# Summing the products of four groups in a row instead of two, in a recommender tower of field-pair products

### What is the reference?

```python
# 32 embedding tables, 64 columns; batch 512; ids[:, f] picks a row of table f
e = stack([tbl_f[ids[:, f]] for f in range(32)], axis=1)      # 512 x 32 x 64
p, q = e[:, ids_x, :], e[:, ids_y, :]                         # all 496 pairs i < j
pw = einsum('bpi,pij->bpj', p, w)                             # w: 496 x 64 x 64
z = einsum('bpj,bpj->bp', pw, q)                              # 512 x 496
h = concatenate([z, dense_ctx], axis=1)                       # 512 x 512
h = maximum(h @ W_top1 + b_top1, 0)
h = maximum(h @ W_top2 + b_top2, 0)
y = h @ W_top3
```

### Which lines change?

The product ring gets eight group slots instead of four. Two batches (four groups) are reduced in a row after every fourth projection, and a group's product is now read at the earliest three projections after its own. The copy of a full bank to `z` moves one group later in ScalarE's program. After the loop the last two batches are reduced together; before, only the last one was.

```diff
-PRODUCT_RING = 4
+PRODUCT_RING = 8
+
+REDUCE_GROUPS = 4
+REDUCE_LAG = 3
...
                 for t in range(Z_TILES - 1):
-                    if g == 2 * (Z_TILE_STEPS * (t + 1) - 1) + 3:
+                    if g == 2 * Z_TILE_STEPS * (t + 1) - 1 + REDUCE_LAG:
                         copy_z(t)
...
                 project(g)
-                if g % 2 == 1 and g >= 3:
-                    reduce((g - 3) // 2)
+                end = g - REDUCE_LAG + 1
+                if end > 0 and end % REDUCE_GROUPS == 0:
+                    for batch in range((end - REDUCE_GROUPS) // 2, end // 2):
+                        reduce(batch)

             pe.wait_ge(mlp_lo_made, 2 + Z_TILES - 1)
             add_to_h1(0, range(Z_TILES - 1))
-            reduce(BATCHES - 1)
+            for batch in range((N_GROUPS - REDUCE_GROUPS) // 2, BATCHES):
+                reduce(batch)
             add_to_h1(1, range(Z_TILES - 1))
```

### What did one profiled run look like?

The page is one execution under the profiler, slowest core; times in us unless marked ns, Lnnn a source line. Parts: engine busy times, 40 slices in busy tenths (PEclk is TensorE's granted clock), DMA queues, the critical chain, the costliest instruction groups (busy, mean ns, idle before and its releaser), DMA issues.

```text
span 236.3 us, 4189 instructions
## 1 busy us (share of the span) xinstructions
PE 221.6 (94%) x1516; PEld 111.4 (47%) x1516; DVE 185.9 (79%) x188; ACT 66.2 (28%) x110; POOL 142.5 (60%) x141
## 2 busy tenths in 40 slices
PE   7995996898997999999999999999999999999995
PEld 7942433343442444444444445544445444555782
DVE  0898409488995989899999989899889989984632
ACT  2106306225404312333062050180202064300221
POOL 3777777777777777777778848888223022950000
PEclk9999599799997999999999999999999999999999
DMA  5933412122381332222224212222100000000000
GB/s 156 394 124 84 136 35 67 32 68 67 103 306 34 72 72 69 72 71 68 73 67 108 67 34 57 60 61 68 44 0 3 0 3 0 0 4 0 3 0 0
DMA packets 10117, 15.84 MB, mean 67 GB/s; under 512 B 2913, under 2 KB 3041, under 8 KB 9970
## 3 DMA queue, kind: packets, MB, share of 16 engines
q1 hardware_dynamic: 5938, 10.86, 14.6%
q0 software_dynamic: 3584, 3.68, 7.6%
q10 hardware_dynamic: 576, 1.05, 1.5%
HBM read 15.57 MB, written 0.00 MB: 66 GB/s over the span
## 4 chain that ended last, share of the span: by engine, by line
PE 56%; POOL 21%; issue 11%; DVE 7%; DMA 3%; ACT 1%; DVEq 0%; POOLq 0%
PE projected L597 28%; POOL rows L344 21%; PE z_sum L616 18%; PE projected L628 6%; DVE product L492 5%; PE turned L562 2%; DMA ids_sb<-in_ids 2%; DMA rows<-in_tbl,ids_sb 2%; PE turned L628 1%; DVE e_lo L474 1%; PE z_sum L682 1%; DVE w_lo L464 1%; ACT w_hi L366 0%; ACT w_raw L438 0%; DVE y L547 0%
## 5 line engine op out<-in xcount | busy, mean ns | idle before, releaser
L492 DVE TENSOR_TENSOR product<-projected,factors 128x1024 f32<-128x1024 f32 x124 | 145.8, 1216 | 29.7 <-ACT factors L377 15.4
L344 POOL DMA_INDIRECT rows<-in_tbl,ids_sb x112 | 112.6, 1005 | 36.0 <-issue 32.2
L616 PE MATMUL z_sum<-product,selector 128*32 128x512 f32 x496 | 67.8, 619 | 2.9 <-DVE product L492 2.4
L597 PE MATMUL projected<-e_hi,w_hi 64*128 64x512 f32 x248 | 57.8, 461 | 5.9 <-DVE e_lo L474 5.6
L597 PEld LDWEIGHTS projected<-e_hi,w_hi 64*128 64x128 f32 x248 | 24.1, 188 | 58.9 <-issue 49.8
L597 PE MATMUL projected<-e_lo,w_hi 64*128 64x512 f32 x248 | 50.4, 398 | 0.0
L597 PE MATMUL projected<-e_hi,w_lo 64*128 64x512 f32 x248 | 50.3, 398 | 0.0
L377 ACT ACTIVATE factors<-turned 128x512 f32<-128x512 f32 x15 | 9.0, 598 | 94.9 <-PE turned L562 85.7
L328 POOL TENSOR_TENSOR w_lo<-w_raw,w_hi 128x512 fp32r<-128x512 f32 x13 | 17.2, 1331 | 23.0 <-ACT w_hi L366 22.9
L597 PEld LDWEIGHTS projected<-e_lo,w_hi 64*128 64x128 f32 x248 | 24.2, 189 | 5.4
L597 PEld LDWEIGHTS projected<-e_hi,w_lo 64*128 64x128 f32 x248 | 24.3, 190 | 2.2
(11 more groups left out here) (51 smaller groups left out, 109.2 us busy)
## 6 DMA issues: line engine op xcount, KB each, us to landing
w_raw<-in_weights SPq DMA_DIRECT2D x31, 256.0 KB, 2.6
rows<-in_tbl,ids_sb POOLq DMA_INDIRECT x112
z<-in_hot_ids ACTq DMA_DIRECT2D x4, 256.0 KB, 6.1
w_sb<-in_tbl SPq DMA_DIRECT2D x4, 256.0 KB, 6.5
w_sb<-in_w SPq DMA_DIRECT2D x1, 1024.0 KB
w_sb<-in_w SPq DMA_DIRECT2D x1, 512.0 KB
ids_sb<-in_ids SPq DMA_DIRECT2D x1, 64.0 KB, 3.9
z<-in_dense SPq DMA_DIRECT2D x4, 8.0 KB
```

The source lines that it names most:

```text
L344: nc.gpsimd.indirect_dma_start(rows_of(m)[:, b, f * EMBED : (f + 1) * EMBED], None, tables[field], bass.IndirectOffsetOnAxis(ap=ids_sb[:, ...
L492: nc.vector.tensor_tensor(product[:, g % PRODUCT_RING, :, :], projected[:, g % PROJECT_RING, :, :], factor, ALU.mult).then_inc(multiply_do ...
L597: last = nc.tensor.matmul(projected[:, g % PROJECT_RING, bank, :], w[half, c % SPLIT_RING, col : col + P], e[half, GROUPS[g][f][0] // 2, : ...
L616: last = nc.tensor.matmul(z_sum[32 * quadrant : 32 * quadrant + 32, :], selector[:, step, :], product[:, tile // 2 % PRODUCT_RING, tile % ...
```

### How long did it take before?

| what | value |
|---|---|
| time, median of 3 runs | 237.37 us (236.53 to 238.42) |
| the profiled execution: own time, span | 238.11 us, 236.3 us |
| TensorE (PE) busy | 221.6 us, 94% of the span |
| VectorE (DVE) busy | 185.9 us, 79% |
| GpSimd (POOL) busy | 142.5 us, 60% |
| ScalarE (ACT) busy | 66.2 us, 28% |
| `multiply`, L492, 124 instructions | 145.8 us busy, mean 1216 ns |
| `reduce`, L616, 496 matmul records | 67.8 us busy |
| VectorE busy in the 10 us from 87 us and from 107 us | 9.87 us and 10.00 us |
| VectorE busy in the 10 us from 137 us and from 177 us | 8.98 us and 9.29 us |
| VectorE at L492 waiting for a projection (L597) | 14.1 us in 30 waits |
| TensorE's longest wait for gathered rows | 1.68 us, until 73.09 us |

### What did the forecast say?

TensorE was taken to bound the kernel from about 127 us to the loop's end, VectorE just keeping up. Gains of 4.5 us there and 0.5 us before, tail unchanged, gave 237.4 - 5.0 = 232.4 us, range 229.5 to 235.8.

### Did it help?

New time over old: 1.016, so slower.

The changed kernel takes 240.26 us (median of 4 runs, 239.46 to 241.25) against 237.19 us (median of 4) before. By the medians it is slower by 3.1 us, 1.3%; the ratio on record is 1.016, 95% interval 1.0114 to 1.0205. One run of a later experiment (241.94 us, the changed kernel with GpSimd's splits made small) was in a slower state than the rest and is left out of that experiment's ratio. The profiled execution took 241.25 us, 3.1 us more than that of before, and its span is 239.4 us against 236.3, so the two traces show the loss at its full size.

What follows compares the result with a forecast made beforehand.

Steps and rivals of the forecast that it cites:

- a gain of 4.5 us from 130 us on: From 130 to 213 us, 16 cycles of four groups, each 0.28 us shorter: 4.5 us less.
- of 0.5 us before: Before 127 us, where VectorE is nearly full and gathers set the pace until 73 us: 0.5 us gained.
- The saving itself: TensorE after about 127 us: half the array-shape swings, 0.33 us each there and back; four groups take 4.83 us, not 5.16.
- The step that failed: Each cycle's fourth projection waits for the first one's product, about when it would start anyway; 0.05 us a cycle allowed.
- so it just keeps up: VectorE after about 127 us: four multiplies take 4.62 us, plus an embedding split every 10 to 14 groups.
- The rival of the prediction: Each of 30 bursts leaves VectorE 0.2 us dry and swings aren't the cost: 6.0 us slower; slower by over 1%, 0.05.
- a second condition: Within the slower case: the array-shape swing on TensorE turns out not to be what costs the 0.33 us.

### Why was the prediction wrong?

**The main cause.** The prediction was 232.4 us, a gain of 4.5 us from 130 us on and of 0.5 us before; 240.26 us was measured. Summing two batches in a row keeps TensorE from projecting for 1.85 us, and with three projected slots in PSUM this closes a loop over two engines: burst 1.85 us, first projection 0.91, handover to VectorE 0.12, first product 1.24, handover back 0.13, fourth projection (which needs the first one's slot) 0.96, together 5.21 us by the rows. The trace has 5.22 us for four groups, where TensorE's own work is 4.83 us and the kernel before took 5.18. With only the first product of each cycle halved the period fell to 4.84 us; with the third one halved, the same work taken from VectorE, it stayed at 5.23. So after 127 us it's the loop through the first product that sets the period, not VectorE's total load. The loop took back the forecast gain. What made the kernel slower are two further costs of similar size: VectorE standing dry behind bursts in the stretch where it has no slack, and its splits held up by GpSimd's (both below; the first was read from traces, the second tried).

**What was right.** The saving itself: each pair of swings between the projection's and the reduction's array shapes costs about 0.33 us. Two batches took 1.85 us instead of 2.00, and with the first product halved in both kernels four groups took 4.84 us with bursts and 5.18 without. The Trainium skill, in TensorEngine Tiling (Array Packing), Key Properties, says that changing the tiling mode drains TensorE. The traces agree in that a swing there and back costs 0.34 us; what the 0.34 us is made of they don't show.

**The step that failed.** "With three projected slots the fourth projection of a cycle waits for the first one's product, about when it would start anyway; I allow 0.05 us a cycle." The wait was named and mis-sized. By TensorE's timeline the fourth projection starts 2.47 us after the first (194.36 to 196.83); with the first product halved, and so no wait, it is 2.21 us (195.75 to 197.96). After the idle time its start-up shows too: 0.89 us to the burst instead of 0.78. With both the term measured 5.22 - 4.83 = 0.39 us a cycle, where 0.05 was allowed. The saving of 0.28 us a cycle became a loss of 0.04 in the regular cycles; a cycle with a turn in it kept 0.15 us or more (5.61 us, where 5.76 to 5.97 were taken before), since the turn fills part of the wait. Over the last 16 cycles, where 4.5 us less was forecast, TensorE took 86.5 us against 85.6 before, and 85.3 against 85.6 with GpSimd's splits made small in both kernels: without collisions almost nothing is gained or lost. The sum had been made with engine totals, 4.62 us of VectorE against 4.83 of TensorE, "so it just keeps up". Both are below the period, and neither sets it: TensorE idles before the fourth projection and VectorE idles 0.60 us after every fourth product.

**The stretch where VectorE is nearly full.** A gain of 0.5 us was added before 127 us; 2.1 us were lost there. In the changed kernel VectorE has no idle time from 99.87 us to past 126 us, so what starves or delays it before or within that time isn't made up. Twice before 100 us a turn follows a burst: in the first case (86.91 us) VectorE stood 2.02 us dry before its first product, 1.10 in the kernel before, in the second 2.02 against 1.06, together 1.9 us more. The same 1.9 us is what the stretch from the turn at about 73 us to the end of the 14th burst (at about 129 us) lost by the order of work alone (55.4 against 53.5 us with GpSimd's splits made small in both). The match was read from traces; no run removed those two waits. That VectorE's load counts here is shown: with the third product of each cycle halved, which is outside the loop, the changed kernel needed 53.8 us for this stretch, and no VectorE split in it was held up; with full products and small GpSimd splits it needed 55.4.

**A second part that no term had.** Three splits of VectorE were held up by GpSimd's, 2.6 us in all beyond 0.68 us each: one at 122.8 us (1.91 us), the others at 157.9 and 175.7 us. With GpSimd's splits made small the changed kernel took 238.18 us and the kernel before 236.65 us, so of the 3.1 us about half, 1.5 us by the medians and 1.9 by the ratios, are these collisions. By TensorE's timeline they cost 0.8 us up to the end of the 14th burst and 1.1 us after it. They aren't made by the bursts. With single batches and the rest of the change kept they cost VectorE 2.8 us; that kernel took 237.48 us (ratio 1.0015, interval 0.9981 to 1.005), but in its profiled execution, 238.75 us and the slowest of ten, a split of 1.92 us is on the chain and the stretch of the last 16 cycles took 86.9 us instead of 85.6. In the trace of the kernel before no VectorE split was held up, but with every fourth product halved in it two were (1.19 and 0.92 us). Whether two splits meet is a matter of their timing, so this part of the loss was bad luck as much as a cost of the change.

**The rival of the prediction.** Its other side was this mechanism, "three slots don't carry VectorE over it", but coupled to a second condition, that the swing isn't what costs the 0.33 us, and priced at 243.4 us. The first half alone happened, and 0.6 us of dryness in each regular cycle, not 0.2, took the saving back. How the chance of slower came to be 0.05 is the same error: the loop was never summed.

**What stays open.** That the order's 1.5 to 1.9 us lie before about 129 us was read from the traces; no run tried the two turns behind bursts by themselves. How often the splits meet outside the profiled executions isn't known. A fourth projected slot, which would open the loop, wasn't tried: the three slots take six PSUM banks of 128x512 f32, `turned` and `z_sum` one each.

### What carries over to other kernels?

Batching one engine's work to save on switches lengthens the time for which it feeds nobody. Before counting the saving, walk once around the ring: burst, first refill, first consumer step, the refill that needs its slot, with handovers; if that sum is above both engines' totals, it is the period (here 5.21 us summed and 5.22 measured, over totals of 4.83 and 4.62). Where the consumer has no idle time, its total counts as well, and each extra pause of it goes to the end. Busy shares near 80% and above 90% on two engines mean that either of them can be pushed onto the path. A delay longer than the idle time of the next few periods (here splits meeting on VectorE and GpSimd, 1.2 us against 0.24 us a period) then reaches the total even in a kernel whose chain is otherwise one engine's.

### What did the runs show of the hardware?

A VectorE subtraction with both inputs in SBUF waits out a GpSimd one whole: 0.68 us alone, 1.24 to 1.92 us when it is the one held up, its end 0.54 to 0.56 us after GpSimd's in each of the six meetings of the changed kernel and of the one with single batches. The Trainium skill, in SBUF — State Buffer, Who interferes with whom, says that a VectorE instruction with two SBUF inputs contends with a GpSimd one that reads SBUF, that the ports they share are an exclusive lock, and that issue order decides who blocks. The traces agree on the full block, for GpSimd too: held up in the kernel before, it ended 1.15 us after VectorE did. Who loses is not plain from the recorded starts: VectorE at 122.82 us and GpSimd at 122.87 gave VectorE 1.91 us, and in the kernel before 122.62 and 122.67, the same 0.05 us apart, gave GpSimd 1.78 us and VectorE its usual 0.68. Nothing like it shows for the products, which have one input in PSUM: in the changed kernel four in a row took 4.60 us with GpSimd splitting beside them (from 162.46 us, GpSimd from 163.73) and 4.62 us with GpSimd idle (from 195.46 us).
